# Writing out the batch loop and the expert-block loop of a one-layer transformer with experts

### What does this kernel compute?

```python
h = relu(grouped_causal_conv(emb_table[x]))          # x [32, 256] tokens, h [32, 256, 128]
n = layernorm(h)
q, k, v = n @ Wq.T, n @ Wk.T, n @ Wv.T               # 8 heads of 16
attn = softmax(q @ k.T * 16 ** -0.5 + rel_bias[clip(i - j)])
h = h + attn @ v
n = layernorm(h)
top_vals, top_idx = top_k(n @ gate_weight.T, 2)      # 16 experts
g = silu(n @ w1[e].T)                                # w1 [16, 512, 128], for each token's two experts
h_mean[e] = mean of g over the tokens that chose e
y_mean[e] = h_mean[e] @ w2[e].T
out = h + sum over k of softmax(top_vals)[k] * y_mean[top_idx[k]]
```

### Which lines change?

The two helpers that drive the loops no longer make hardware loops: every step and every turn is written out, with the batch or turn as a plain number. Wait counts and addresses that depended on it become constants. The increments of two semaphores that nobody waits on, which stood in loop steps only, go. GpSimd's small loop of 16 turns that loads w2 is written out too. Addresses and experts of blocks still come from the plan by registers.

```diff
-def settled(eng, passed, b):
-
-    if not isinstance(b.n, int):
-        eng.sem_inc(passed, 1)
...
-    def __init__(self, quad, off, in_loop):
-        self.n = off + 4 * quad
-        self.par = off % 2
-        self.quarter = off % 4
-        self.half = off // 2 + 2 * quad
-        self.live = in_loop or 0 <= off < BATCH
...
-def run_steps(eng, step, loop_to=LOOP_TO):
-
-    for s in range(FIRST_STEP, LOOP_FROM):
-        step(lambda d: Batch(0, s + d, False))
-    with eng.Fori(LOOP_FROM // 4, loop_to // 4) as quad:
-        for u in range(4):
-            step(lambda d: Batch(quad, u + d, True))
-    for s in range(loop_to, LAST_STEP + 1):
-        step(lambda d: Batch(0, s + d, False))
...
-def run_turns(eng, turn):
-
-    turn(0)
-    with eng.Fori(1, TURNS - 1) as i:
-        turn(i)
-    turn(TURNS - 1)
+    def __init__(self, n):
+        self.n = n
+        self.par = n % 2
+        self.quarter = n % 4
+        self.half = n // 2
+        self.live = 0 <= n < BATCH
+
+
+def run_steps(eng, step):
+
+
+    for s in range(FIRST_STEP, LAST_STEP + 1):
+        step(lambda d: Batch(s + d))
...
+def run_turns(turn):
+
+
+    for i in range(TURNS):
         turn(i)
...
-            with g.Fori(0, E) as i:
+            for i in range(E):
...
                     for k in range(TOP_K):
                         for t in range(NT):
                             c = k * NT + t
-                            settled(g, S["pool_passed"], b)
                             g.indirect_dma_start(expert_rows[0:ZERO_ROW, :],
...
                     g.wait_ge(S["stat_dve"], STAT * b.n + STAT)
-                    settled(g, S["pool_passed"], b)
                     g.tensor_scalar(var_eps[b.par][:, :], moments[b.par][:, :, 1], EPS, None, ALU.add).then_inc(
...
                             v.wait_ge(S["scores_mm"], H * b.n + h + 1)
-                            settled(v, S["vector_passed"], b)
                         u = P - P * t
...
-            run_steps(sp, step, LOOP_TO - 4)
+            run_steps(sp, step)
             finish_sync(sp)
...
-            run_steps(v, step, LOOP_TO - 4)
+            run_steps(v, step)
             finish_vector(v)
```

More of the change, by code:

```diff
@@ L67, with is_batch @@
 FIRST_STEP, LAST_STEP = -6, BATCH + 2
-LOOP_FROM, LOOP_TO = 4, 28
 BIAS_STEP = -2
-def settled(eng, passed, b):
-    if not isinstance(b.n, int):
-        eng.sem_inc(passed, 1)
 class Batch:
-    def __init__(self, quad, off, in_loop):
-        self.n = off + 4 * quad
-        self.par = off % 2
-        self.quarter = off % 4
-        self.half = off // 2 + 2 * quad
-        self.live = in_loop or 0 <= off < BATCH
-def run_steps(eng, step, loop_to=LOOP_TO):
-    for s in range(FIRST_STEP, LOOP_FROM):
-        step(lambda d: Batch(0, s + d, False))
-    with eng.Fori(LOOP_FROM // 4, loop_to // 4) as quad:
-        for u in range(4):
-            step(lambda d: Batch(quad, u + d, True))
-    for s in range(loop_to, LAST_STEP + 1):
-        step(lambda d: Batch(0, s + d, False))
-def written_out(batch, n):
-    return isinstance(batch.n, int) and batch.n == n
-def run_turns(eng, turn):
-    turn(0)
-    with eng.Fori(1, TURNS - 1) as i:
+    def __init__(self, n):
[7 more added lines that the diff above has]
+        step(lambda d: Batch(s + d))
+def is_batch(batch, n):
+    return batch.n == n
+def run_turns(turn):
+    for i in range(TURNS):
         turn(i)
-    turn(TURNS - 1)
 def wait(eng, semaphore, count):
-    if not isinstance(count, int) or count > 0:
+    if count > 0:
         eng.wait_ge(semaphore, count)
@@ L283, in tower_kernel @@
         rank_mm slot_dve""".split()
-        names += ["vector_passed", "pool_passed"]
         S = {n: sem(n) for n in names}
@@ L416, in load @@
                     sp.dma_start(block_rows[u], expert_rows[bass.ds(row, P), :]).then_inc(block_in[u], 16)
-            run_turns(sp, load)
+            run_turns(load)
             out_v = out.rearrange("b (t p) d -> p (b t) d", p=P)
@@ L428, in finish_gpsimd @@
             source = w2.rearrange("(q g) (a d) f -> (g a) q d f", q=4, d=QUAD)
-            with g.Fori(0, E) as i:
+            for i in range(E):
                 for q in range(4):
-                    g.dma_start(w2_in_quads[QUAD * q:QUAD * (q + 1), bass.ds(i, 1), :],
-                                source[bass.ds(i, 1), q, :, :].rearrange("a d f -> d a f")).then_inc(S["w2_in"], 16)
+                    g.dma_start(w2_in_quads[QUAD * q:QUAD * (q + 1), i:i + 1, :],
+                                source[i:i + 1, q, :, :].rearrange("a d f -> d a f")).then_inc(S["w2_in"], 16)
         def finish_scalar(act):
@@ L456, in turn_of_blocks @@
                 for u in range(UNROLL):
-                    if not isinstance(turn, int) or turn < TURNS - 1 or u < UNROLL - AHEAD:
+                    if turn < TURNS - 1 or u < UNROLL - AHEAD:
                         copy_rows(UNROLL * turn + u + AHEAD, u + AHEAD)
                     silu(UNROLL * turn + u, u)
-            run_turns(act, turn_of_blocks)
+            run_turns(turn_of_blocks)
             for i, bank in enumerate((bank_a, bank_b)):
@@ L533, in add_hidden @@
                     v.tensor_tensor(here, here, hidden[u % 2], ALU.add).then_inc(S["summed"], 1)
-            run_turns(v, add_hidden)
+            run_turns(add_hidden)
             v.wait_ge(S["w2_in"], 16 * 4 * E)
@@ L591, in products @@
                         turn_rows(turn, u + AHEAD)
-                    elif not isinstance(turn, int) or turn < TURNS - 1:
+                    elif turn < TURNS - 1:
                         turn_rows(turn + 1, u + AHEAD - UNROLL)
@@ L602, in finish_tensor @@
                 turn_rows(0, u)
-            run_turns(pe, products)
+            run_turns(products)
             pe.wait_ge(S["gates_done"], 1)
@@ L654, in step @@
             def step(at):
-                if written_out(at(0), BIAS_STEP - 1):
+                if is_batch(at(0), BIAS_STEP - 1):
                     shift_bias()
@@ L811, in bias_piece @@
                 def bias_piece(i):
-                    if written_out(at(0), BIAS_STEP):
+                    if is_batch(at(0), BIAS_STEP):
                         act.wait_ge(S["bias_ps"], i + 1)
@@ L873, in step @@
                 bias_piece(1)
-                if written_out(at(0), BATCH):
+                if is_batch(at(0), BATCH):
                     zero_sums(act, 5, ZERO_PARTS)
@@ L981, in tile_of @@
                     return hres[:, bass.ds(NT * b.n + t, 1), :].rearrange("p t d -> p (t d)")
-                if written_out(at(1), 0):
+                if is_batch(at(1), 0):
                     v.wait_ge(S["bias_done"], 6)
@@ L1015, in step @@
                                     qk_part[b.par][:, :, 0, :], ALU.subtract).then_inc(S["rest_done"], 1)
-                if written_out(at(0), BATCH + 1):
+                if is_batch(at(0), BATCH + 1):
                     zero_sums(v, 0, 5)
@@ L1113, in bias_piece @@
                 def bias_piece(i):
-                    if not written_out(at(0), BIAS_STEP):
+                    if not is_batch(at(0), BIAS_STEP):
                         return
```

### Where does the old version spend its time?

One profiled execution on the slowest core, in us unless ns is written; L12 is line 12 of the kernel. 1 busy time (PEld: TensorE's weight loads), 2 busy tenths in 40 slices (PEclk: granted clock), 3 DMA queues, 4 the chain that ended last, 5 costly groups with the idle time before them and its releaser, 6 DMA issues.

```text
span 717.1 us, 18308 instructions
## 1 busy us (share of the span) xinstructions
PE 606.2 (85%) x4522; PEld 403.7 (56%) x4523; DVE 526.4 (73%) x2379; ACT 469.8 (66%) x1107; POOL 296.0 (41%) x508
## 2 busy tenths in 40 slices
PE   3879988888887888888778888899629999999947
PEld 2647766565675666667556666666414444444423
DVE  4367887877886886887688887888485777777775
ACT  1338877766775866677676777678816777777700
POOL 4222355554554545455455555555647730000000
PEclk9989999999998999999999999999958999999979
DMA  2443343232433233233223333231036642222108
GB/s 56 144 110 87 77 104 100 77 95 66 100 95 84 79 83 94 74 94 98 72 76 92 92 92 84 66 82 45 30 102 167 164 113 67 68 67 69 33 1 234
DMA packets 109138, 63.37 MB, mean 88 GB/s; under 512 B 14326, under 2 KB 105987, under 8 KB 109083
## 3 DMA queue, kind: packets, MB, share of 16 engines
q1 hardware_dynamic: 100594, 49.61, 27.0%
q0 software_dynamic: 6176, 12.66, 6.0%
q10 hardware_dynamic: 2313, 0.53, 0.4%
HBM read 23.87 MB, written 13.71 MB: 52 GB/s over the span
## 4 chain that ended last, share of the span: by engine, by line
PE 47%; DVE 21%; issue 15%; POOL 10%; DMA 2%; ACT 2%; DVEq 1%; ACTq 1%; SPq 0%; POOLq 0%
PE ps_score L598 9%; PE ps_turn L598 9%; POOL expert_rows L749 5%; DVE scored L975 5%; PE ps_turn L1153 5%; PE ps_score L1139 5%; PE ps_val L1176 4%; PE bank_b L1245 4%; POOL rstd L760 3%; PE bank_a L1201 2%; DVE xn L1043 2%; DVE largest_at L345 1%; DVE row_max L975 1%; DMA bias_t<-in_L_attn_rel_pos_bias 1%; DVE o_norm L1059 1%
## 5 line engine op out<-in xcount | busy, mean ns | idle before, releaser
L975 DVE CUSTOM_DVE_ANT_0 scored<-ps_score,arena 128x256 f32<-128x256 f32 x512 | 202.8, 414 | 39.2 <-PE ps_score L1139 21.0
L832 ACT ACTIVATE probs<-ps_turn 128x512 f32<-128x512 f32 x256 | 152.5, 601 | 94.7 <-PE ps_turn L1153 76.1
L749 POOL DMA_INDIRECT expert_rows<-xn,slot_i x128 | 127.6, 997 | 100.6 <-DVE slot_i L397 69.6
L1153 PE MATMUL ps_turn<-ident,scored 128*128 128x128 f32 x1024 | 157.8, 277 | 0.7 <-ACT probs L832 0.6
L1139 PE MATMUL ps_score<-arena 96*128 96x256 bf16 x512 | 101.3, 280 | 46.4 <-DVE row_max L975 40.7
L533 DVE TENSOR_TENSOR scored<-scored,probs 128x512 f32 x144 | 99.7, 692 | 44.8 <-ACT probs L450 44.6
L1153 PEld LDWEIGHTS ps_turn<-ident,scored 128*128 128x128 f32 x1024 | 121.1, 143 | 7.9 <-ACT probs L832 1.4
L824 ACT ACTIVATE scored<-scored,minus_max 128x256 f32<-128x256 f32 x256 | 115.4, 504 | 0.0
L1139 PEld LDWEIGHTS ps_score<-arena 96*128 96x128 bf16 x512 | 38.5, 99 | 80.2 <-DVE row_max L975 58.6
L598 PE MATMUL ps_score<-w1T,probs 128*128 x144 | 73.8, 608 | 0.2 <-issue 0.2
L598 PE MATMUL ps_turn<-w1T,probs 128*128 x144 | 72.6, 600 | 0.0
(11 more groups left out here) (219 smaller groups left out, 996.3 us busy)
## 6 DMA issues: line engine op xcount, KB each, us to landing
arena<-qk_part SPq DMA_DIRECT2D x384, 64.0 KB
probs<-expert_rows SPq DMA_DIRECT2D x72, 64.0 KB, 1.8
xnT<-expert_rows SPq DMA_DIRECT2D x72, 64.0 KB, 1.8
tok<-in_x SPq DMA_DIRECT2D x32, 128.0 KB
w_in<-in_L_ffn_w SPq DMA_DIRECT2D x32, 128.0 KB, 3.5
arena<-in_L_ffn_w POOLq DMA_DIRECT2D x64, 64.0 KB, 2.2
out<-hres SPq DMA_DIRECT2D x16, 256.0 KB, 2.7
expert_rows<-xn,slot_i POOLq DMA_INDIRECT x128
```

Source lines behind the costliest of these rows:

```text
L749: g.indirect_dma_start(expert_rows[0:ZERO_ROW, :], bass.IndirectOffsetOnAxis(slot_i[b.par][:, c:c + 1], 0), xn2[b.par][:, t, :], None).the ...
L832: act.activation(probs[:, h, :], ps_turn[h % 2][:, :], ACT.Exp).then_inc(S["exp_done"], 1)
L975: v.tensor_tensor_reduce(scored[:, b.par, h, t * T:(t + 1) * T], ps_score[h % 2][:, t * T:(t + 1) * T], bias[:, h, u:u + T], 1.0, LOW, ALU ...
L1153: mm = pe.matmul(bank[:, j * T + t * P:j * T + (t + 1) * P], scored[:, b.par, h, t * T + j * P:t * T + (j + 1) * P], ident[:, :], start=(j ...
```

### What were the times without the change?

| | |
|---|---|
| time, median of 3 runs | 719.16 us (717.37 to 719.51) |
| span of the profiled execution | 717.1 us |
| TensorE busy | 606.2 us, 85% |
| VectorE busy | 526.4 us, 73% |
| ScalarE busy | 469.8 us, 66% |
| GpSimd busy | 296.0 us, 41% |
| chain that ended last | PE 47%, DVE 21%, issue 15%, POOL 10% |
| instruction queues | q14: 41 packets, 0.34 MB; q8: 14 packets, 0.23 MB |

### Faster or slower?

Run time went down by 2.4%.

The written-out kernel takes 700.91 us (700.01 to 701.6) where the kernel before takes 719.25 us in the same comparison: ratio 0.9758, interval 0.9737 to 0.9778. The gain is 18.3 us. The time lies in the forecast range of 687 to 705 us, and the gain is 6 us short of the 24 us forecast.

A forecast was written before the change was run, and what follows sets the result against it. Attention was taken as bound by a ring of short hand-overs between engines, the expert blocks by TensorE alone. 719.2 - 13 (branches back) - 10 (scatters) - 1 (loop entry and exit) = 695 us, range 687 to 705.

The forecast's parts named there:

- VectorE's branches back: VectorE's batch loop: each branch back costs about 3.2 us net; five turns have four, so removing them gains 13 us.
- GpSimd's scatters: Attention, GpSimd's loop: first scatter starts 0.28 us after the slots, not 0.85; 0.4 us for 24 batches, 10 us gained.
- entering and leaving the loops: At the loops' ends: writing them out saves perhaps 1 us.
- computed wait counts, addresses and extra increments: Removed in GpSimd's loop, with the scatters starting 0.57 us sooner; VectorE's own computed addresses are worth nothing.
- The expert blocks: Expert blocks: TensorE alone sets the pace, busy 20.00 of 20.00 us, so cheaper control gains nothing.
- The rival: VectorE's 3.1 us stretches are instruction fetch; written out, eight instead of four, no scatter gain: about 732 us; slower given 0.04.

### Why was the prediction right on the branch, and its gain 6 us too large?

The forecast was 695 us (687 to 705), a gain of 24 us: 13 us from VectorE's branches back, 10 us from GpSimd's scatters and 1 us from entering and leaving the loops. The kernel took 700.9 us, a gain of 18.3 us.

**The cause of the gain is VectorE's branch back.** The prediction read four stops of 3.1 us off the chain of waits and priced the branches back at 13 us net. In the trace after, the four steps that held them are 12.8 us shorter (70.96 to 58.13 us). With the loop given back to VectorE alone the kernel took 714.6 us against 700.9 us; with the loops given back to all engines but VectorE it took 704.3 us. TensorE's granted clock also fell to 0.50 in the kernel before, mostly near the stops, and not in the written-out one, but with VectorE's loop alone three such steps ran at a clock of 1.00 and still took 17.37 to 17.68 us, against 14.54 us written out. This step of the prediction stood.

**The term that was mis-sized is the scatters.** The prediction gave 10 us to GpSimd starting its scatters 0.57 us sooner behind the slots, 0.4 us for each of 24 batches. The start did move, from 0.85 to 0.28 us behind the slots, and VectorE's wait for the root behind them fell from 1.44 to 0.85 us. But the 20 steps of the loops without such a stop together gained 3.3 us, and a step where only the other engines' writing out differs gained 0.09 us (14.63 to 14.54). By that, some 2 us are the scatters; the rest can be the branches back of the other engines, about 0.3 us a turn, which the prediction left out. The prediction had looked at the idle time of VectorE behind the scatters and not at what VectorE would meet when it came earlier. It met GpSimd's subtraction for q and k, whose start is tied to a cast on ScalarE and did not move. VectorE's two small comparisons, which take 0.29 us alone, took 0.78 us with GpSimd in its loop and 1.27 us written out, because they now began with the subtraction and ended with it: 0.49 us given back of 0.57 us.

That this is the cause is shown by all but taking the subtraction away (one column instead of 256, in both forms of the kernel). The same step then gained 0.63 us from the same change (14.20 to 13.57 us), and the distance between the looped and the written-out kernel grew from 18.3 to 31.4 us. The subtraction's own length was not what held the step: the chain of the written-out kernel passes through the comparisons and not through the subtraction.

The Trainium skill, "SBUF — State Buffer", section "SBUF: two separate sides", says that VectorE and GpSimd share a pair of ports as an exclusive lock, which a VectorE operation with two inputs in SBUF and a GpSimd operation that reads SBUF each hold for their whole length. The trace agrees: each comparison reads two tiles in SBUF, one of the two took up to 1.18 us instead of 0.18 us, and they ended within 0.04 us of the 1.16 us subtraction.

**The reason for the scatters' delay was left mixed, and one half of it was empty.** The prediction named computed wait counts, addresses and extra increments together. With only the increments put back ahead of the scatters and all counts constant, the first scatter again started 0.82 us behind the slots (0.85 us in the loop, 0.28 us written out) and the step again took 14.63 us. The increments were the delay.

**The expert blocks gave nothing, as forecast.** TensorE is busy 20.00 of 20.00 us before and after, and from batch 25's first scatter to the end the two kernels take 247.1 and 247.0 us.

**The rival was wrong about the time, and about the hardware perhaps half right.** The prediction's rival, 732 us, said that the stops are instructions being fetched, and that a straight program would pay them too. The second part is false: written out, the chain has no such stop over the batches. For the first part there is evidence: with two steps a turn VectorE branches back nine times and the kernel takes 705.8 us, against 714.6 us with four steps and four branches; a turn costs 0.44 us extra instead of 3.1 us, and one instruction queue (q14) brings 8 packets instead of 24 from 100 to 340 us. Written out, that queue brings 14, with no stop. So the stop belongs to the branch back of a long turn and not to every branch. That it is the fetch is argued from the packets and not shown. The prediction's "a branch back costs 3.2 us" was right for this loop only.

The Trainium skill, "Advanced Engine Details and Errata", section "Control Flow Timing", gives about 108 ns for a compare-and-branch. A step of the short turn with its branch took 0.34 us more than a written-out step, which leaves room for it; the 3.1 us of the long turn are not explained by it.

**Left open:** the first scatter came 1.8 us sooner after the change, in steps that were written out in both kernels. Over the six profiles with the full subtraction it came between 87.80 and 90.39 us with no order that the edits explain. Nearly two of the 18.8 us between the spans may be no effect of the change; if so, they brought the total nearer to the forecast by luck.

### What carries over to other kernels?

Look at each engine's waits with no releaser at the branches back of a loop: if they are near 3 us, try a shorter turn before writing everything out. Here halving it brought about 9 of the 14 us that writing out VectorE's loop brought. When an engine is to come earlier by half a microsecond, follow it to the next operation that it shares with another engine, and check whether that one moves too. An increment that nobody waits on is not free on GpSimd ahead of a scatter.

### What did the runs show of the hardware?

- VectorE with a turn of four steps was idle for 2.95 to 3.37 us at each branch back (eight stops in two kernels), each with a packet of the instruction queue q14; with a turn of two steps it was idle 0.45 to 0.51 us there (nine branches), with no packet of that queue.
- One increment of a semaphore ahead of each of GpSimd's four scatters delayed the first by 0.54 us (0.28 to 0.82 us behind its input); the gaps between the four stayed at 0.30 us.
- TensorE's granted clock fell to 0.50 five times between 160 and 340 us in the kernel before, once in the kernel with VectorE's loop alone, and never from 90 to 470 us in the written-out one. The one fall was followed by a step of 16.02 us instead of 14.54 us.
- Two VectorE comparisons of 128x32 elements took from 0.29 to 1.27 us, and the time grew with how much of a 1.16 us GpSimd subtraction lay ahead of them. Cutting that subtraction to one column took 28.1 us off the written-out kernel (700.9 to 672.8 us), 0.97 us a step.
